# Attention of a perceiver layer rewritten in pairs of slots, with a new order on four engines

**Profile.** One profiled execution on the slowest core, in us unless ns is written; L12 is line 12 of the kernel. 1 busy time (PEld: TensorE's weight loads), 2 busy tenths in 40 slices (PEclk: granted clock), 3 DMA queues, 4 the chain that ended last, 5 costly groups with the idle time before them and its releaser, 6 DMA issues.

```text
span 558.1 us, 16770 instructions
## 1 busy us (share of the span) xinstructions
PE 491.4 (88%) x6731; PEld 319.1 (57%) x6731; DVE 436.1 (78%) x667; ACT 313.8 (56%) x312; POOL 294.0 (53%) x262
## 2 busy tenths in 40 slices
PE   0669999999999999999999955969899999999993
PEld 0136556565565655565666542824587887887641
DVE  2857988888878889888892699795569999999417
ACT  3146564565565655655555372755358988888310
POOL 2347888888888878888669440484100110110050
PEclk9999999999999999999999996989899999999998
DMA  7994777777778677787598721269549999998143
GB/s 250 236 272 89 236 227 215 194 204 222 236 231 223 167 218 236 222 250 183 112 359 362 282 90 62 78 248 420 197 173 363 418 419 415 415 419 345 40 128 116
DMA packets 48222, 133.54 MB, mean 239 GB/s; under 512 B 6450, under 2 KB 31282, under 8 KB 37426
## 3 DMA queue, kind: packets, MB, share of 16 engines
q1 hardware_dynamic: 44500, 120.88, 65.6%
q0 software_dynamic: 3680, 12.06, 6.0%
HBM read 96.74 MB, written 11.01 MB: 193 GB/s over the span
## 4 chain that ended last, share of the span: by engine, by line
PE 70%; DVE 11%; POOL 6%; DMA 6%; issue 4%; ACT 1%; SPq 1%; DVEq 0%; POOLq 0%; ACTq 0%
PE bank L976 11%; PE bank L1010 11%; PE bank L995 9%; PE bank L1019 6%; PE bank L1150 5%; PE bank L1151 5%; PE bank L1152 5%; DMA kt<-in_keysT 4%; POOL xs_rows L631 3%; PE bank L1078 3%; POOL ps L588 2%; PE bank L1228 2%; PE bank L1230 2%; PE bank L1229 2%; DVE mx L682 2%
## 5 line engine op out<-in xcount | busy, mean ns | idle before, releaser
L682 DVE TENSOR_REDUCE mx<-bank 128x1 f32<-128x512 f32 x256 | 170.9, 689 | 34.7 <-PE bank L976 33.8
L459 ACT ACTIVATE pt<-bank 128x1024 f32<-128x1024 f32 x128 | 130.9, 1024 | 105.9 <-PE bank L995 105.7
L588 POOL TENSOR_TENSOR ps<-pt 128x512 f32<-128x512 f32 x128 | 162.1, 1271 | 45.3 <-ACT pt L459 43.8
L976 PE MATMUL bank<-kstk,q 96*128 96x512 f16 x256 | 103.1, 405 | 18.5 <-DVE mx L682 10.7
L777 DVE SCALAR_TENSOR_TENSOR ws<-wst,ws 128x2048 f16<-128x2048 f32 x51 | 116.8, 2311 | 2.3 <-ACT ws L482 2.1
L482 ACT ACTIVATE ws<-wst 128x2048 f16<-128x2048 f32 x48 | 90.6, 1904 | 9.3 <-PE bank L1218 5.9
L1010 PE MATMUL bank<-pt,v 128*32 128x128 f32 x2048 | 83.2, 281 | 3.9 <-ACT pt L459 3.9
L568 POOL TENSOR_TENSOR kl<-kt,kh 128x512 f16<-128x512 f32 x62 | 71.5, 1158 | 27.0 <-ACT kh L432 27.0
L1150 PE MATMUL bank<-xt,ws 128*128 128x128 f16 x480 | 81.2, 219 | 0.0
L1152 PE MATMUL bank<-xt,ws 128*128 128x128 f16 x480 | 81.2, 219 | 0.0
L1151 PE MATMUL bank<-xt,ws 128*128 128x128 f16 x480 | 81.2, 219 | 0.0
(11 more groups left out here) (161 smaller groups left out, 641.7 us busy)
## 6 DMA issues: line engine op xcount, KB each, us to landing
wst<-in_ffw SPq DMA_DIRECT2D x51, 1024.0 KB, 10.8
kt<-in_keysT SPq DMA_DIRECT2D x16, 1024.0 KB, 5.1
kstk<-kh SPq DMA_DIRECT2D x128, 128.0 KB, 2.5
v<-in_vals SPq DMA_DIRECT2D x16, 1024.0 KB, 6.8
kstk<-kl SPq DMA_DIRECT2D x64, 128.0 KB, 2.6
xs_rows<-biases SPq DMA_DIRECT2D x15, 256.0 KB, 3.4
x_tok<-xs_rows POOLq DMA_DIRECT2D x15, 256.0 KB, 8.6
ys_rows<-xn POOLq DMA_DIRECT2D x15, 256.0 KB, 6.5
```

The lines of the kernel that those rows point to most:

```text
L459: act.activation(pt[:, hs % 4, :, :, :].rearrange("p j a t -> p (j a t)"), bank[:, 2 * (hs % 2):2 * (hs % 2) + 2, :].rearrange("p j n -> p ...
L588: pool.tensor_tensor(ps2[:, hs % 4, :, :], pt[:, hs % 4, 0, :, :], pt[:, hs % 4, 1, :, :], ALU.add)\
L682: dve.tensor_reduce(mx[:, a, q:q + 1], bank[:, 4 + k % 2, :], AX.X, ALU.max).then_inc(m_taken, 1)
L976: pe.matmul(bank[:, 4 + k % 2, :], q1[:, a, :], kstk[0:KS, off % 2, a, q * 512:(q + 1) * 512], start=True, stop=True).then_inc(m_ready, 1)
```

**Old kernel.**

| what | before |
|---|---|
| runs | 559.0, 562.66, 562.51 us; median 562.51 us |
| profiled execution | 559.89 us, span 558.1 us |
| TensorE (PE) busy, in 156 to 198 us | 39.93 of 42 us |
| VectorE (DVE) busy there | 34.03 us |
| ScalarE (ACT) busy there | 24.35 us |
| GpSimd (POOL) busy there | 36.13 us |
| granted TensorE clock there | 1.00 |
| TensorE idle there ahead of max_scores (L976) | 2.1 us |
| one copy of queries by VectorE (L676, L699) | 0.42 us |

**Computes.**

```python
# B 4, T 128, W 512, S 2048, 16 heads of d 32: 16 groups of (batch, 4 heads)
x = x + xattn(layernorm(x), ctx)           # the change is here
x = x + scan_block(layernorm(x))           # gated scan, unchanged
x = x + ffn(layernorm(x))                  # 8 experts, top 2, unchanged

def xattn(x, ctx):
    q, k, v = heads(x) * d**-0.25, heads(ctx) * d**-0.25, heads(ctx)
    w = softmax(einsum('bthd,bshd->bhts', q, k), axis=-1)
    return einsum('bhts,bshd->bthd', w, v).reshape(B, T, W) @ w_proj.T + b_proj
```

**Change tried.** The loops over groups are written out, and each engine's order is now built of pairs of slots. TensorE issues a pair's f16 products (scores and three to five maxima), then its f32 products together: denominators of the pair before, values, and the direct denominators. The first five maxima of a group come one pair earlier than before. In slots 3 and 7 of each group GpSimd makes no sum; TensorE makes the denominators of these from the exponentials directly, with eight products instead of four. ScalarE, not VectorE, copies the transposed and shifted queries, and these lie in the upper halves of banks 6 and 7, outside the ring of two banks; q1 has two buffers. GpSimd's and SyncE's work on keys moves to other places of the order.

```diff
-MT = 2 + HG * HG
+MB = HG * HG
...
-    q1 = temp("q1", [KS, HG, P], F16)
+    q1 = temp("q1", [KS, 2, HG, P], F16)
...
+    PLAIN = (3, 7)
+    SUMS = [hs for hs in range(HS) if hs not in PLAIN]
+    NS, ND = len(SUMS), len(PLAIN)
+    MAXIMA = (range(5, 9), range(9, 13), range(13, MB), range(0, 5))
...
+    def is_plain(n):
+        return n % HS in PLAIN
...
+    def maxima_in(i, p):
+        j = i + 1 + p // 3
+        return [(j, k) for k in MAXIMA[p] if j < G]
+    def scores_in(i, p):
+        return [n for n in (HS * i + 2 * p + 2, HS * i + 2 * p + 3) if n < HS * G]
...
+        def take_queries(j):
+            act.wait_ge(qT_ready, j + 1)
+            if j >= 2:
+                act.wait_ge(m_ready, MB * (j - 1))
+            act.activation(q1[:, j % 2, :, :], half_bank(6 + (j + 1) % 2)[0:KS, 512:1024]
+                           .rearrange("k (a t) -> k a t", a=HG), ACT.Copy).then_inc(q1_done, 1)
+        def take_shifted(j):
+            act.wait_ge(sh_ready, j + 1)
+            if j >= 2:
+                act.wait_ge(st_done, HS * (j - 1))
+            act.activation(q2[:, j % 2, :, :], half_bank(6 + j % 2)[0:KM, 512:1024]
+                           .rearrange("k (a t) -> k a t", a=HG), ACT.Copy).then_inc(q2_done, 1)
...
+        exponent(0)
+        exponent(1)
+        for i in range(G):
+            for p in range(HS // 2):
+                for n in scores_in(i, p):
+                    exponent(n)
+                if p == 1 and i + 2 < G:
+                    take_queries(i + 2)
+                if p < 2 and i + 3 < G:
+                    split_keys(i + 3, p)
+                if p == 2 and i + 1 < G:
+                    take_shifted(i + 1)
...
+        def pair_sum(n):
+            pool.wait_ge(exp_done, n + 1)
+            if sums(n) >= 4:
+                pool.wait_ge(den_done, sums(n) - 3)
+            pool.tensor_tensor(ps2[:, sums(n) % 4, :, :], pt[:, n % 4, 0, :, :], pt[:, n % 4, 1, :, :], ALU.add)\
+                .then_inc(add_done, 1)
...
+        for i in range(G):
+            for hs in range(HS):
+                if not is_plain(hs):
+                    pair_sum(HS * i + hs)
+                if hs in (3, 5) and i + 3 < G:
+                    for a in range(hs - 3, hs - 1):
+                        split_keys(i + 3, a)
...
-        def take_queries(i, off):
-            dve.wait_ge(m_ready, MT * at(i, off) + 1)
-            dve.tensor_copy(q1[:, :, :], half_bank(4)[0:KS, 0:512].rearrange("k (a t) -> k a t", a=HG))\
-                .then_inc(m_taken, 1)
-        def take_max(i, off, k):
+        def take_max(j, k):
...
-        def take_shifted(i, off):
-            dve.wait_ge(m_ready, MT * at(i, off) + MT)
-            if not isinstance(at(i, off), int) or off >= 2:
-                dve.wait_ge(st_done, HS * at(i, off - 1))
-            dve.tensor_copy(q2[:, off % 2, :, :], half_bank(5)[0:KM, 0:512].rearrange("k (a t) -> k a t", a=HG))\
-                .then_inc(m_taken, 1)
...
-        def body(i, off, total):
-            more = exists(off, total, 1)
-            if more:
-                for k in range(1, 13):
-                    take_max(i, off + 1, k)
-                if exists(off, total, 2):
-                    token_queries(i, off + 2)
-                for k in range(13, MT - 1):
-                    take_max(i, off + 1, k)
-                shift(i, off + 1)
-            if not (total and off == 0):
-                invert(i, off - 1)
-            if more:
-                take_shifted(i, off + 1)
-            if not (total and off == 0):
-                divide(i, off - 1)
-            if exists(off, total, 2):
-                take_queries(i, off + 2)
...
-        run_groups(dve, body, scale_win)
-        invert(0, G - 1)
-        divide(0, G - 1)
+        for i in range(G):
+            if i == G - 1:
+                scale_win()
+            for p in range(HS // 2):
+                for j, k in maxima_in(i, p):
+                    take_max(j, k)
+                if p == 0 and i > 0:
+                    invert(i - 1)
+                    divide(i - 1)
+                if p == 2 and i + 1 < G:
+                    shift(i + 1)
+                if p == 3 and i + 3 < G:
+                    token_queries(i + 3)
+        invert(G - 1)
+        divide(G - 1)
...
+        def queries(j):
+            pe.wait_ge(xs_step, 3 * j + 3)
+            if j >= 3:
+                pe.wait_ge(o_free, j - 2)
             for a in range(HG):
-                mm = pe.transpose(half_bank(4)[0:KS, a * P:(a + 1) * P], xs[:, off % 2, a, 0:KS], idh[:, :])
-            mm.then_inc(m_ready, 1)
...
+        def scores(n):
+            i, hs = divmod(n, HS)
+            if hs == 0:
+                pe.wait_ge(q2_done, i + 1)
+            if n >= 2:
+                pe.wait_ge(exp_done, n - 1)
+            for j in range(2):
+                tile = 2 * hs + j
+                for a in range(HG):
+                    mm = pe.matmul(bank[:, 2 * (n % 2) + j, a * P:(a + 1) * P],
+                                   kstk[:, i % 2, a, tile * P:(tile + 1) * P], q2[:, i % 2, a, :],
+                                   start=True, stop=True)
+            mm.then_inc(st_done, 1)
+        def values(n):
+            i, hs = divmod(n, HS)
+            pe.wait_ge(exp_done, n + 1)
+            if hs == 0:
+                pe.wait_ge(v_in[i % 2], 16 * (i // 2 + 1))
+                if i >= 2:
+                    pe.wait_ge(o_free, i - 1)
+            for j in range(2):
+                tile = 2 * hs + j
+                for a in range(HG):
+                    mm = pe.matmul(bank[a * HD:(a + 1) * HD, 6 + i % 2, 0:P], v[:, i % 2, tile, a * HD:(a + 1) * HD],
+                                   pt[:, n % 4, j, a, :], start=(tile == 0), stop=(tile == J - 1),
+                                   skip_group_check=True)
+            mm.then_inc(pv_done, 1)
+        def direct_denominators(n):
+            i = n // HS
+            for j in range(2):
+                for a in range(HG):
+                    mm = pe.matmul(bank[a * HD:(a + 1) * HD, 6 + i % 2, P:2 * P], ones[:, :], pt[:, n % 4, j, a, :],
+                                   start=False, stop=False, skip_group_check=True)
+            mm.then_inc(direct_done, 1)
...
-        SPREAD = [(1, 2, 3), (4, 5, 6), (7, 8, 9), (10, 11, 12), (13, 14, 15), (16,)]
-        def body(i, off, total):
-            more = exists(off, total, 1)
-            for hs in range(HS):
-                tenants = list(SPREAD[hs]) if more and hs < len(SPREAD) else []
-                def one_max():
-                    if tenants:
-                        max_scores(i, off + 1, tenants.pop(0))
-                one_max()
-                for j in range(2):
-                    if hs + 1 < HS:
-                        scores(i, off, hs + 1, j)
-                    elif more:
-                        scores(i, off + 1, 0, j)
-                one_max()
-                if hs == 7 and exists(off, total, 2):
-                    queries(i, off + 2)
-                if hs == 6 and more:
-                    shifted(i, off + 1)
-                values(i, off, hs, 0)
-                values(i, off, hs, 1)
-                one_max()
-                if hs > 1:
-                    denominators(i, off, hs - 2)
-                elif not (total and off == 0):
-                    denominators(i, off - 1, HS - 2 + hs)
-        run_groups(pe, body)
-        denominators(0, G - 1, HS - 2)
-        denominators(0, G - 1, HS - 1)
+        queries(0)
+        queries(1)
+        for k in range(MB):
+            max_scores(0, k)
+        shifted(0)
+        for i in range(-1, G):
+            for p in range(HS // 2):
+                if i < 0 and p < 3:
+                    continue
+                tenants = maxima_in(i, p)
+                for j, k in tenants[0:2]:
+                    max_scores(j, k)
+                for a, n in enumerate(scores_in(i, p)):
+                    scores(n)
+                    if p == 1 and a == 0 and i + 2 < G:
+                        queries(i + 2)
+                    for j, k in tenants[2 + a:3 + a]:
+                        max_scores(j, k)
+                for j, k in tenants[4:]:
+                    max_scores(j, k)
+                if i < 0:
+                    continue
+                done = [HS * i + 2 * p, HS * i + 2 * p + 1]
+                for n in (done[0] - 2, done[1] - 2):
+                    if n >= 0 and not is_plain(n):
+                        denominators(n)
+                for n in done:
+                    values(n)
+                for n in done:
+                    if is_plain(n):
+                        direct_denominators(n)
+                if p == 2 and i + 1 < G:
+                    shifted(i + 1)
+        denominators(HS * (G - 1) + SUMS[-1])
```

More of the change, by code:

```diff
@@ L217, in build_program @@
     xs_step = sem("xs_step")
+    qT_ready = sem("queries_transposed")
+    q1_done = sem("queries_copied")
+    sh_ready = sem("shifted_transposed")
```

(244 more changed lines are left out.)

26 lines of the change are left out of this document (6 added, 20 removed).

**Forecast.** TensorE and VectorE, almost in step in the attention groups through two banks, were taken to bound it; 16.92 to 16.1 us a group, minus 0.8 us over 15 groups, minus 12 us, gave 550 us, range 534 to 564.

**After the run.** The kernel now needs 2.8% more time.

The kernel after takes 576.09 us (median of 4 runs, 575.55 to 577.4) where the kernel before takes 561.5 us (4 runs, 559.0 to 562.66): a ratio of 1.0276, 95% interval 1.0238 to 1.0315. It is slower by 14.6 us; the forecast was 550 us, with a range of 534 to 564 us. The profiled execution of after took 577.4 us, with a span of 575.6 us.

What follows compares the result with a forecast made beforehand.

Steps and rivals of the forecast that it cites:

- GpSimd loses two of eight sums, but does not bind: In each attention group GpSimd makes two fewer pair sums, but was not taken to limit the time; no gain priced.
- walk through the four pairs of slots: Attention group: pairs of roughly 3.5, 4.4, 3.5 and 4.7 us, 16.1 us a group, minus 0.8 us each.
- 1.8 less 0.5 us: TensorE per group: f16/f32 detours fall from about 13 to 4, minus 1.8 us; direct denominators add about 0.5 us.
- the bursts of maxima: Three to five maxima per burst with two banks: the third and fourth wait for reduces, 0.2 to 0.4 us each.
- the work ahead of the first group and the end are about even: The 21 maxima ahead of the first group and the end were expected to cost about the same as before.
- priced as a cost of 0.5 us a group: Two slots per group send eight f32 products to the denominators instead of four: about plus 0.5 us on TensorE.
- The way to the other side: Bursts and VectorE's other work leave two banks unserved 1.2 us a group: 17.3 us, whole 569 us; slower given 0.13.

Runs made afterwards that it cites:

- all four variants: Kernel after with: GpSimd quiet during the shift (559.97 us); all eight sums on GpSimd (568.46); front order of before (574.62); quiet shift plus all eight sums (567.15).

**Why the prediction was wrong.**

**The main cause of the measured outcome.** In the new order GpSimd's key split and a pair sum lie beside the two short VectorE instructions that finish a group's shift (they write the negated maxima into the queries). These take 0.87 and 1.19 us instead of 0.18 us each, and TensorE stands idle for 1.45 us ahead of the transposes of these shifted queries, in twelve of the groups. With only GpSimd's work moved away from the shift, the kernel took 559.97 us instead of 576.09 us, level with the 560.97 us measured for the kernel before beside it, and a plain group took 16.43 us instead of 17.54 us. The Trainium skill, page "SBUF — State Buffer", section "SBUF: two separate sides", says that GpSimd shares a pair of ports with those VectorE instructions that run in a two-port mode or have two SBUF inputs: whichever starts first holds an exclusive lock for its whole instruction, and the other blocks. By that rule these VectorE instructions end only after GpSimd's have; the trace agrees, with ends 0.02 and 0.03 us after GpSimd's. That the cast runs in such a mode no run here shows.

**The step that failed: "GpSimd loses two of eight sums, but does not bind."** The forecast gave no reason; by busy time alone it is so (254.1 us of 575.6). But GpSimd sets the length of VectorE's casts and subtractions that fall beside it. The forecast's walk through the four pairs of slots had no term for that: it priced a wait ahead of the shifted transposes at nothing. Nor was it the work between the last maximum and these transposes that went missing: from the start of that maximum TensorE has about 2.0 us of other work in the kernel before (152.76 to 154.78 us) and about 2.1 us in the kernel after (160.72 to 162.79 us). That covers a shift of two instructions of 0.18 us; it doesn't cover 0.87 and 1.19 us. What the order before had, and the forecast took for granted, is that GpSimd's split ended at 154.25 us and its next sum started at 154.74 us, after the shift's last instruction (154.33 to 154.51 us).

**A group of 16.1 us was forecast.** The walk, that is the sum of the four pairs, was near in what it did price: with GpSimd's work moved away from the shift (the shift free, below) a group took 16.43 us. TensorE's busy time fell as argued, if less: 192.46 us over twelve groups before, 16.0 us each, to 196.05 us over thirteen with the shift free, 15.1 us each (granted clock 1.00 in both), a saving of 0.96 us where 1.8 less 0.5 us was forecast. Waits of 0.2 to 0.4 us were forecast in the bursts of maxima; the kernel after shows one of 0.33 us in a plain group. With the shift free it rose to 0.75 us, behind two casts for new queries of 0.80 and 1.31 us that GpSimd's sums still hold up. ScalarE's copy of the shifted queries adds a wait of 0.26 us that the forecast didn't price.

**That the work ahead of the first group and the end are about even was wrong too.** The transposes of the second group's shifted queries come 4.6 us later than before, the stretch after the last ones is 1.2 us longer. Restoring the old order of the front alone brought 1.7 us there by the trace (574.62 us as a whole). TensorE in the front of the kernel after, waiting first for ScalarE's copy, then for a maximum (the kernel before waits 3.56 us ahead of its first maximum, and once 3.55 us for the exponentials):

```profile
21.21 1.03 PE L974 MATMUL bank<-kstk,q 96*128 96x512 f16 x2 [7.05 <-ACT q L444]
...
44.94 0.61 PE L974 MATMUL bank<-kstk,q 96*128 96x512 f16 x1 [3.53 <-DVE mx L697]
```

A part of the rest may be the landing of the second key tile, at 15.67 us before and at 17.3 to 18.7 us in the kernel after and in all four variants of it; why it differs was not settled, and no run shows it by itself. This is where the group's gain went that was left after the shift was freed: against the kernel before, the kernel with the shift free is 3.6 us behind at its second shifted transposes, gains 8.0 us over the fourteen groups from there, loses 0.7 us at the end of the attention and some 2 us after it, in single executions; the medians are level.

**The direct denominators were priced as a cost of 0.5 us a group.** TensorE does pay about that, 0.6 us: each of the two direct stretches lasts 0.55 us where a set made from GpSimd's sums lasts about 0.24 us. But with the shift free, making all eight sums on GpSimd again gave 567.15 us instead of 559.97 us. So as a whole they pay for themselves. The trace puts it down to the same conflict, at the making of new queries: the wait for a maximum behind these grew from 0.75 to 2.06 us.

**The way to the other side** named in the forecast was that VectorE's other work leaves the ring of two banks unserved for another 1.2 us a group, so that a group takes 17.3 us and the whole 569 us (its own numbers, 0.38 us over 15 groups, give 568 us). Against 17.54 us a group it is close in size, but by luck: the wait was not at the ring of two banks, and GpSimd as its source was not seen. A slower kernel was given a chance of 0.13.

**What to carry to other kernels.**

Judge an engine not by its busy share alone, but also by what its instructions lie beside: a four-element VectorE instruction on the critical chain took as long as the GpSimd instruction next to it had left. When an order is rewritten, look for short VectorE casts and subtractions whose longest duration is far above their shortest; if a slow one ends with a GpSimd instruction, move that instruction behind the chain, or let it wait for the chain's end. Then compare the chain's length with the work that covers it at the held durations, not only at the shortest: here about 2 us of TensorE's work hid the shift at 0.18 us an instruction and did not hide it at 0.87 and 1.19 us.

**What the hardware showed that was not expected.**

Not every VectorE instruction was held. The reduction of the maxima from SBUF (negm, 128x16 elements) took 0.17 us while GpSimd's split ran beside it, and the reductions out of the banks kept 0.67 to 0.69 us in both kernels. Those held were casts and two-input subtractions from SBUF to SBUF, where they fell beside GpSimd's work.

A second loss came through TensorE's clock, and it followed the idle time. Three of the twelve groups of the kernel after took 18.6 us instead of 17.5. The windows of such a group (stretch, its length, busy time and count of PE, PEld, DVE, ACT and POOL, then granted clock, DMA share, GB/s):

```profile
145.00:146.00 1.00, 0.40 (x5) 0.36 (x6) 0.55 (x1) 0.00 (x0) 0.51 (x1) 1.00 0.93 194
147.00:148.00 1.00, 1.00 (x15) 0.88 (x12) 0.98 (x2) 0.62 (x1) 0.00 (x0) 0.74 0.95 207
148.00:149.00 1.00, 1.00 (x6) 0.32 (x3) 0.44 (x2) 0.99 (x2) 0.52 (x1) 0.50 1.15 202
150.00:151.00 1.00, 1.00 (x31) 0.92 (x23) 1.00 (x2) 0.00 (x0) 1.00 (x1) 0.56 1.01 426
152.00:153.00 1.00, 0.92 (x10) 0.53 (x8) 0.71 (x2) 0.05 (x1) 0.00 (x0) 1.00 0.63 106
```

After the idle time that ends at 145.60 us the granted clock falls to 0.50, the lower of its two levels, and is back at 1.00 by 152 us. The other nine groups have the same idle time and no such fall; what sets them apart was not found. The three cost about 3.3 us together. In the profiled execution with GpSimd's work moved away from the shift the clock stayed at 1.00 from 72.3 to 285.2 us, so part of the 16 us that this move gave back probably came this way.
